# Two biases folded into their weights, with one added to every feature of the normalised rows

## The edit

In setup the bias of the query is spread over its weights: with s the column sums of wq, wq + (bq + 1 - s) / 256 takes its place. The feed-forward's weights, which were centred by their mean, are centred by their mean less bias / 256. In combine ScalarE adds one to every feature when it rounds the turned rows to their high half, and VectorE adds one when it makes the low half. A normalised row has mean zero, so the row plus one, times the new weights, gives product and bias. The second normalised rows were only scaled; they are now centred too, by a bias of ScalarE that a new operation on VectorE (mb, minus mean times scale) makes. The bias matmuls of psQ and psY are gone, that of psF stays. The core of the diff:

```diff
...
-                nc.vector.tensor_scalar(ffn_less[:], ffn_mean[:], -1.0 / D, None, ALU.mult).then_inc(ffn_centred, 1)
+
+                nc.vector.scalar_tensor_tensor(out=ffn_sum[:], in0=ffn_mean[:], scalar=-1.0, in1=ffn_b[:],
+                                               op0=ALU.mult, op1=ALU.add).then_inc(ffn_centred, 1)
                 dve.wait_ge(ffn_centred, 2)
+                nc.vector.tensor_scalar(ffn_less[:], ffn_sum[:], 1.0 / D, None, ALU.mult).then_inc(ffn_centred, 1)
+                dve.wait_ge(ffn_centred, 3)
...
+                dve.wait_ge(q_summed, 1)
+
+                nc.vector.scalar_tensor_tensor(out=q_mid[:], in0=psG[:, 0:D], scalar=-1.0, in1=b_q[:],
+                                               op0=ALU.mult, op1=ALU.add).then_inc(q_folded, 1)
+                dve.wait_ge(q_folded, 1)
+                for c in range(DC):
+                    nc.vector.scalar_tensor_tensor(out=mixq_b[:, c, :], in0=q_mid[:], scalar=1.0 / D,
+                                                   in1=mixq[:, c, :], op0=ALU.mult, op1=ALU.add).then_inc(q_folded, 1)
+                dve.wait_ge(q_folded, 1 + DC)
...
-                nc.vector.tensor_tensor(K.b_parts[:], b_high[:], b_low[:], ALU.add).then_inc(parts, 1)
-                K.mixq.fill(nc, dve, mixq[:], split, 0)
+                nc.vector.tensor_tensor(K.b_parts[:, 0, :], b_high[:], b_low[:], ALU.add).then_inc(parts, 1)
+                K.mixq.fill(nc, dve, mixq_b[:], split, 0)
...
+                for c in range(DC):
+                    mm = nc.tensor.matmul(psG[:, 0:D], all_ones[:], mixq[:, c, :], start=(c == 0), stop=(c == DC - 1))
+                mm.then_inc(q_summed, 1)
...
-                        nc.vector.tensor_tensor(xnT[st.s].low[:], psT[:], xnT[st.s].high[:], ALU.subtract
-                                                ).then_inc(S["Tl"], 1)
+                        nc.vector.scalar_tensor_tensor(out=xnT[st.s].low[:], in0=psT[:], scalar=1.0,
+                                                       in1=xnT[st.s].high[:], op0=ALU.add, op1=ALU.subtract
+                                                       ).then_inc(S["Tl"], 1)
...
-                        nc.vector.tensor_tensor(xmT[m.s].low[:], psM[:], xmT[m.s].high[:], ALU.subtract
-                                                ).then_inc(S["Ml"], 1)
+                        nc.vector.scalar_tensor_tensor(out=xmT[m.s].low[:], in0=psM[:], scalar=1.0,
+                                                       in1=xmT[m.s].high[:], op0=ALU.add, op1=ALU.subtract
+                                                       ).then_inc(S["Ml"], 1)
+                    if d.valid():
+                        d.wait(dve, S["rs"])
+                        d.wait_free(dve, S["xm"], HT)
+                        nc.vector.scalar_tensor_tensor(out=mb[d.s][:], in0=mv[d.s][:, :, 0], scalar=-1.0,
+                                                       in1=rs[d.s][:], op0=ALU.mult, op1=ALU.mult
+                                                       ).then_inc(S["mb"], 1)
...
-                def bias(to, row):
-
-                    nc.tensor.matmul(to, K.ones2[:], K.b_parts[:, row:row + 1, :].to_broadcast([P, HT, D]),
-                                     start=True, stop=False)
+                def bias(to):
+
+                    nc.tensor.matmul(to, K.ones2[:], K.b_parts[:].to_broadcast([P, HT, D]), start=True, stop=False)
...
-                        bias(psQ[q.s][:], 0)
                         for n in range(HT):
                             for c in range(DC):
                                 mm = split_matmul(nc, psQ[q.s][:, n, :], xnT[q.s], K.mixq,
                                                   (slice(None), c, slice(n * P, (n + 1) * P)), (slice(None), c),
-                                                  start=False, stop=(n == HT - 1 and c == DC - 1))
+                                                  start=(c == 0), stop=(c == DC - 1))
...
-                        bias(psF[:], 1)
+                        bias(psF[:])
...
-                        bias(psY[:], 2)
                         for n in range(HT):
                             for c in range(DC):
                                 mm = split_matmul(nc, psY[:, n, :], xmT[e.s], K.ffnT,
                                                   (slice(None), c, slice(n * P, (n + 1) * P)), (slice(None), c),
-                                                  start=False, stop=(n == HT - 1 and c == DC - 1))
+                                                  start=(c == 0), stop=(c == DC - 1))
...
-                        nc.scalar.copy(xnT[st.s].high[:], psT[:]).then_inc(S["Th"], 1)
+                        nc.scalar.activation(xnT[st.s].high[:], psT[:], ACT.Identity, bias=K.one[:]
+                                             ).then_inc(S["Th"], 1)
...
-                        nc.scalar.copy(xmT[m.s].high[:], psM[:]).then_inc(S["Mh"], 1)
+                        nc.scalar.activation(xmT[m.s].high[:], psM[:], ACT.Identity, bias=K.one[:]
+                                             ).then_inc(S["Mh"], 1)
...
-                        d.wait(act, S["rs"])
+                        d.wait(act, S["mb"])
                         d.wait_free(act, S["M"])
                         for n in range(HT):
-                            nc.scalar.activation(xm[d.s][:, n, :], x1[d.slot(4)][:, n, :], ACT.Copy,
-                                                 scale=rs[d.s][:, n:n + 1]).then_inc(S["xm"], 1)
+                            nc.scalar.activation(xm[d.s][:, n, :], x1[d.slot(4)][:, n, :], ACT.Identity,
+                                                 scale=rs[d.s][:, n:n + 1], bias=mb[d.s][:, n:n + 1]
+                                                 ).then_inc(S["xm"], 1)
...
```

More of the change, by code:

```diff
@@ L247, in setup @@
         b_k = t.sb("b_k", [P, D])
[L248 to L253, removed]
+        b_q = t.sb("b_q", [P, D])
+        q_mid = t.sb("q_mid", [P, D])
+        mixq_b = t.sb("mixq_b", [P, DC, D])
+        ffn_b = t.sb("ffn_b", [P, DC])
+        ffn_sum = t.sb("ffn_sum", [P, DC])
+        all_ones = t.sb("all_ones", [P, P])
+        b_rows = t.sb("b_rows", [P, D])
+        b_first = t.sb("b_first", [P, D])
+        b_second = t.sb("b_second", [P, D])
+        b_high = t.sb("b_high", [P, D], F32R)
+        b_round = t.sb("b_round", [P, D], F32R)
+        b_low = t.sb("b_low", [P, D])
         two_rows = t.sb("two_rows", [P, 1])
@@ L281, in setup @@
         skip_nat, skip_done, edge_zero = t.sems("skip_turned", "skip_done", "edge_zero")
+        ones_set, cols_copied, q_summed, q_folded = t.sems("all_ones_set", "cols_copied", "q_summed", "q_folded")
         sel_set, split, fills_set, edge_set, fills_out, n2m_copied, ffn_centred = t.sems(
@@ L303, in setup @@
             loads.append((tile[:], row_of(A[b]).to_broadcast([P, D])))
-        for n, b in enumerate(("L0_mix_bq", "L0_mix_bo", "L0_ffn_bias")):
-            loads.append((b_rows[:, n, :], row_of(A[b]).to_broadcast([P, D])))
+        for tile, b in ((b_q, "L0_mix_bq"), (b_rows, "L0_mix_bo")):
+            loads.append((tile[:], row_of(A[b]).to_broadcast([P, D])))
+        for c in range(DC):
+            loads.append((ffn_b[:, c:c + 1], A["L0_ffn_bias"][c * P:(c + 1) * P].rearrange("(p a) -> p a", a=1)))
         def units(v):
@@ L335, in _ @@
                 nc.gpsimd.memset(K.edgeT[:], 0.0).then_inc(edge_zero, 1)
+                nc.gpsimd.memset(all_ones[:], 1.0).then_inc(ones_set, 1)
+                nc.gpsimd.memset(K.one[:], 1.0).then_inc(ones_set, 1)
                 nc.gpsimd.memset(prev_i[:], -1).then_inc(edges_filled, 1)
@@ L403, in _ @@
                     nc.vector.tensor_copy(cols.rearrange("p u t -> p t u"),
-                                          ps[:, 0:T * NU].rearrange("p (t u) -> p t u", t=T))
+                                          ps[:, 0:T * NU].rearrange("p (t u) -> p t u", t=T)).then_inc(cols_copied, 1)
                 dve.wait_ge(weights_in, 16 * len(loads))
@@ L417, in _ @@
                 nc.vector.tensor_copy(K.sel_m[:], sel_m[:])
-                nc.vector.tensor_scalar(b_rows[:, 0, :], b_rows[:, 0, :], 1.0, None, ALU.add).then_inc(parts, 1)
+                nc.vector.tensor_scalar(b_q[:], b_q[:], 1.0, None, ALU.add).then_inc(parts, 1)
                 dve.wait_ge(parts, 1)
+                dve.wait_ge(q_summed, 1)
[6 more added lines that the diff above has]
+                dve.wait_ge(q_folded, 1 + DC)
                 nc.vector.tensor_scalar(b_first[:], b_rows[:], K.ident[:, 0:1], None, ALU.mult)
@@ L473, in _ @@
                 mm.then_inc(weights_turned, 1)
-                pe.wait_ge(ffn_centred, 2 + DC)
+                pe.wait_ge(ones_set, 2)
+                pe.wait_ge(cols_copied, 3)
+                for c in range(DC):
+                    mm = nc.tensor.matmul(psG[:, 0:D], all_ones[:], mixq[:, c, :], start=(c == 0), stop=(c == DC - 1))
+                mm.then_inc(q_summed, 1)
+                pe.wait_ge(ffn_centred, 3 + DC)
                 for i in range(DC):
```

(6 more changed lines are left out.)

## What the kernel has to compute

```python
xn = layernorm(x)                                   # no scale, no shift
x1 = x + gnn(xn, edge_attr, src, dst) + mixer(xn)
x2 = x1 + layernorm(x1) @ ffn_weight.T + ffn_bias

# mixer, 8 heads of 32, linear attention over all nodes
q = elu(xn @ wq + bq) + 1
k = elu(xn @ wk + bk) + 1
v = xn @ wv + bv
kv, k_sum = einsum("lhd,lhe->hde", k, v), sum(k, rows)
mixer = ((q @ kv) / (q . k_sum + 1e-6)) @ wo + bo
```

## The kernel as it stood

| | us |
|---|---|
| median of 3 runs | 3509.99 (3507.61 to 3518.74) |
| the profiled execution, its span | 3497.06, 3495.2 |
| busy in the whole span: PE, DVE, ACT, POOL | 3062.2, 2960.9, 1931.1, 2382.7 |
| busy in 2700 to 3300 us (combine): PE, DVE, ACT, POOL | 600.00, 590.69, 473.92, 453.74 |
| granted TensorE clock in that stretch | 1.00 |
| bias matmul in 2100 to 3300 us, mean of one: psF, psQ, psY | 0.484, 0.481, 0.394 |
| ScalarE's exponential of psQ with a bias, and its rounding of psT, mean of one | 0.688, 0.588 |
| half-units in 2100 to 3300 us (the exponential of psQ) | 168 times |

### Its profile

One profiled execution on the slowest core, in us unless ns is written; L12 is line 12 of the kernel. 1 busy time (PEld: TensorE's weight loads), 2 busy tenths in 40 slices (PEclk: granted clock), 3 DMA queues, 4 the chain that ended last, 5 costly groups with the idle time before them and its releaser, 6 DMA issues. The chain is left out here.

```text
span 3495.2 us, 82573 instructions
## 1 busy us (share of the span) xinstructions
PE 3062.2 (88%) x20325; PEld 2765.3 (79%) x20349; DVE 2960.9 (85%) x8073; ACT 1931.1 (55%) x4227; POOL 2382.7 (68%) x2687
## 2 busy tenths in 40 slices
PE   3777888799999999999246659999999999999999
PEld 2555666698888888888224449999999999999998
DVE  4666788688888888888777769999999999999998
ACT  2555666333323333223035558777777777777776
POOL 3767788677777777777123337777777777777775
PEclk9999999999999999999668989999999999999999
DMA  3999999765656665655149953333333333333432
GB/s 107 200 195 205 225 240 235 208 198 189 193 189 194 191 195 190 191 187 175 34 123 184 213 150 104 111 112 111 108 108 108 111 113 109 108 108 110 111 110 75
DMA packets 317926, 535.66 MB, mean 153 GB/s; under 512 B 72724, under 2 KB 141868, under 8 KB 317680
## 3 DMA queue, kind: packets, MB, share of 16 engines
q1 hardware_dynamic: 261428, 432.03, 44.9%
q0 software_dynamic: 56448, 103.06, 12.1%
HBM read 326.85 MB, written 208.03 MB: 153 GB/s over the span
## 5 line engine op out<-in xcount | busy, mean ns | idle before, releaser
L791 POOL DMA_INDIRECT at_kv<-kv_tab,at_idx x392 | 399.7, 1020 | 120.2 <-issue 119.2
L1437 POOL DMA_INDIRECT cb_ax<-run_tab,cb_last_edge x392 | 386.0, 985 | 132.1 <-issue 109.2
L797 POOL DMA_INDIRECT at_qd<-q_tab,at_idx x392 | 374.2, 955 | 119.6 <-issue 114.4
L998 ACT ACTIVATE at_ex<-at_z,minus_one 128x512 f32<-128x512 f32 x196 | 142.0, 724 | 428.3 <-DVE at_z L838 428.3
L960 PE MATMUL at_acc<-at_xn,at_phi 128*128 128x257 f32 x1568 | 372.2, 380 | 0.0
L225 POOL DMA_INDIRECT pos_tab<-pj_pos x294 | 300.0, 1020 | 79.9 <-issue 68.3
L179 PE MATMUL at_psK<-mixks_high,at_xnT_low 128*128 128x384 f32 x784 | 297.1, 379 | 41.4 <-DVE at_z L838 41.3
L960 PEld LDWEIGHTS at_acc<-at_xn,at_phi 128*128 128x128 f32 x1568 | 288.5, 190 | 32.5
L592 DVE TENSOR_TENSOR pj_pr<-pj_psP,b_kvqs 128x512 f32<-128x512 f32 (+1 forms) x392 | 191.1, 550 | 116.3 <-DMA q_tab<-pj_pr 115.3
L671 ACT ACTIVATE pj_xn<-pj_x,pj_mr 128x256 f32<-128x256 f32 x392 | 214.3, 596 | 114.4 <-DVE pj_mr L600 114.2
L180 PE MATMUL at_psK<-mixks_low,at_xnT_high 128*128 128x384 f32 x784 | 264.9, 338 | 0.0
(11 more groups left out here) (275 smaller groups left out, 11262.4 us busy)
## 6 DMA issues: line engine op xcount, KB each, us to landing
pj_x<-in_x_dram SPq DMA_DIRECT2D x98, 512.0 KB, 7.2
kv_tab<-pj_pr SPq DMA_DIRECT2D x98, 512.0 KB
at_x<-in_x_dram SPq DMA_DIRECT2D x98, 512.0 KB
cb_x<-in_x_dram SPq DMA_DIRECT2D x196, 256.0 KB, 3.2
out_dram<-cb_y SPq DMA_DIRECT2D x196, 256.0 KB
q_tab<-pj_pr SPq DMA_DIRECT2D x98, 256.0 KB
vj_tab<-at_vj SPq DMA_DIRECT2D x98, 256.0 KB, 2.2
skip_tab<-at_skip SPq DMA_DIRECT2D x98, 256.0 KB
```

Of the source, the lines that this page charges most:

```text
L791: nc.gpsimd.indirect_dma_start(out=kv[st.slot(6)][:, n, :], out_offset=None, in_=K.kv_tab[:, :], in_offset=bass.IndirectOffsetOnAxis(ap=id ...
L797: nc.gpsimd.indirect_dma_start(out=qd[st.slot(6)][:, n, :], out_offset=None, in_=K.q_tab[:, :], in_offset=bass.IndirectOffsetOnAxis(ap=idx ...
L1437: nc.gpsimd.indirect_dma_start(out=ax[st.slot(8)][:, n, 0, :], out_offset=None, in_=K.run_tab[:, :], in_offset=bass.IndirectOffsetOnAxis(a ...
```

## A guess before measuring

VectorE, nearly level with TensorE, was taken to bound combine: up to 21 us gained from its wait, about 16 us added by mb, the low halves adding nothing to 0.05 us each half-unit, most likely 5 us more: 3515 us, range 3488 to 3545.

## Timing with the edit

New time over old: 1.0304, so slower.

The change made the kernel slower: 3615.03 us median (3606.53 to 3628.04) against 3508.8 us before, a ratio of 1.0304 with a 95% interval of 1.0263 to 1.0344. The profiled execution took 3606.53 us, its span is 3604.8 us.

A forecast was written before the change was run, and what follows sets the result against it.

The forecast's parts named there:

- TensorE and VectorE stand almost level: In combine: TensorE busy throughout, VectorE waiting only 17.6 us in 1200 us, so a TensorE saving counts only as VectorE follows.
- some 6.5 us per half-unit: In combine: TensorE alone without the bias matmuls of psQ and psY, some 0.6 us less per half-unit.
- VectorE alone needs 7.04 us per half-unit: In combine: of 7.14 us per half-unit VectorE waits 0.105 us for psY, so the gain is at most 21 us.
- mb costs VectorE 0.08 us: In combine: the added small operation costs 0.08 us per half-unit, 16 us in all, up to 0.16 if its waits cost.
- The two low halves: In combine on VectorE: becoming scalar_tensor_tensor, which holds the engine 0.60 us like tensor_tensor, they add nothing to 0.05 us.
- ScalarE gets 0.1 us more in each of four activations: In combine: bias costs an estimated 0.1 us per activation; ScalarE has over 1 us per half-unit to spare.
- The set-up comes out even: In setup: small loads and two matmuls added, as much lost on VectorE's bias rows, nothing distinguishable from zero.
- The forecast of some 5 us more: In combine: VectorE then needs 7.12 to 7.25 us against 7.14, from 4 us less to 20 more, most likely 5 more.
- The way to the other side: In combine: mb hides behind 128x512 operations, VectorE stays at 7.04 us, time about 3492 us; chance of faster 0.20.

## Review

### Why the prediction was wrong

The main cause: the change added a VectorE operation of 128 x 2 elements (mb, minus mean times scale) with both inputs in SBUF, at a place in the round where GpSimd runs its 1.27 us subtraction of two SBUF tensors. It was held up until that subtraction ended, lasted 0.85 us and kept VectorE's next operation back by 0.77 us in the round that was read; in 194 of 196 half-units it ended 0.01 to 0.05 us after the subtraction. In the last two, with nothing on GpSimd, it took 0.16 us. VectorE already filled the round, so the last stage went from 1433.9 to 1551.4 us. With mb alone taken out (and the centring with it, so that the output is another) the kernel took 0.9841 of the time of before. With mb in place but GpSimd's operations swapped, so that a shorter one (0.72 us) stood beside it, mb fell to 0.298 us in the median and the kernel to 1.0027. With mb made of two operations that have one tensor input each, they took 0.24 us together and the kernel 1.0017. With mb freed of its dependence on GpSimd, but both inputs still in SBUF, it stayed at 0.836 us in the median.

The Trainium skill, "SBUF — State Buffer", section "Who interferes with whom", states that a VectorE instruction with two SBUF inputs contends with a GpSimd instruction that reads SBUF; its section "Summary: rules for kernel authors" adds that the one that issues second is blocked until the first ends. By that rule mb ends with the GpSimd operation that was running when it began, and the traces agree: 2703.32 against 2703.29 us with the change, 2905.31 against 2905.28 us with the operations swapped.

The steps of the prediction, in short, and what became of them:

- TensorE and VectorE stand almost level, and a saving on TensorE can be taken only as far as VectorE follows: right. TensorE came down to 536.84 of 600 us with the change, and nothing of it was gained while VectorE took longer. What TensorE alone would need, some 6.5 us per half-unit, was a little low: both biases were priced at 0.32 us, but psY's cost 0.24 (rows below, 2705.09 to 2705.33), so some 6.6 us is nearer, an estimate.
- VectorE alone needs 7.04 us per half-unit, so 0.105 us can be gained: mis-sized. Without mb its round was 6.97 us, against 7.14 before, and combine was 39.9 us shorter in place of the 21 us foreseen. The 0.105 us was recorded idle time only. In the round read before the change the operations that add psF (to x) and psY (to y) stood 0.70 us apart (2706.24 and 2706.94) with no idle time recorded; without mb they stand 0.59 apart. So part of the wait for psY was probably hidden by the overlap of the two instructions, where no idle time is booked.
- mb costs VectorE 0.08 us, at most 0.16, as its small neighbours ve and ge do: this is the step that failed. It cost 0.77 us. With that in place of 0.08 the prediction's own sum gives 7.04 + 0.77 = 7.81 us per half-unit, and 7.79 was measured. The neighbours have one tensor input each, and no long GpSimd operation ran beside them. Neither was asked of mb. The trace of before had both facts: GpSimd's subtraction ran there at 2704.88 to 2706.17 us, from just after the start of the operation (2704.77) behind which mb was put. The VectorE operations that already ran beside it (the low halves of xm and o, and qn) take their first input from PSUM, so none of them showed the cost. For an idle GpSimd the price of 0.08 was about right: the last two mb kept the next operation back by 0.11 and 0.08 us.
- The two low halves, now scalar_tensor_tensor, cost nothing to 0.05 us more: right, at nothing. From the low half of xm to the next operation is 0.54 us without mb, against 0.55 before.
- ScalarE gets 0.1 us more in each of four activations and has room: right. The rounding of psT went from 0.588 to 0.668 us, the scaling of xm from 0.496 to 0.594, and ScalarE then waited 239.3 us of 1200 for mb.
- The set-up comes out even: not separated by a run. Combine began at 2050.0 us after and 2057.9 us before, one trace each; in four traces on the other chip it began anywhere from 2088 to 2119 us, so these 8 us tell neither a gain nor a loss.

The rows of the kernel before on which this rests (start, us, engine, line, operation):

```profile
2704.77 0.63 DVE L1553 TENSOR_TENSOR cb_xmT_low<-cb_psM,cb_xmT_high 128x512 fp32r<-128x512 f32 x1
...
2704.88 1.29 POOL L1457 TENSOR_TENSOR cb_qnT_low<-cb_qnF,cb_qnT_high 128x512 fp32r<-128x512 f32 x1
...
2705.09 0.39 PE L1580 MATMUL cb_psY<-b_parts,ones 128*128 128x512 f32 x1
...
2705.32 0.68 DVE L1558 TENSOR_TENSOR cb_qn<-cb_psQ,cb_rn 128x512 f32<-128x512 f32 x1
2705.33 0.28 PE L179 MATMUL cb_psY<-ffnT_high,cb_xmT_low 128*128 128x256 f32 x1
...
2706.24 0.68 DVE L1499 TENSOR_TENSOR cb_x<-cb_x,cb_psF 128x512 f32<-128x512 f32 x1
...
2706.94 0.69 DVE L1503 TENSOR_TENSOR cb_y<-cb_x,cb_psY 128x512 f32<-128x512 f32 x1
```

The forecast of some 5 us more had the sign of the result by luck: with mb at its price of 0.08 us and the measured 6.97 us for the rest, the round would have been some 7.05 us (an estimate), shorter than the 7.14 of before. The slower kernel comes from the hold-up alone. The way to the other side, that VectorE gets its whole wait back and the kernel becomes faster, shows only with mb gone. Its 3492 us was mis-added: 0.105 us in 196 half-units is 21 us, so about 3489. And combine is 41% of the span before (1433.9 of 3495.2 us), where the prediction said about half.

### What to carry to other kernels

Before a small operation is put on a full VectorE, look up what GpSimd runs at that place in the timeline: with two SBUF inputs it may last until GpSimd's operation ends, whatever its size. Price it by an operation with inputs of the same kind beside the same neighbour, not by one of the same size. Where it can be written with one tensor input and a scalar per partition (0.24 us for two here), or read an input from PSUM as the low halves and qn do, or stand beside a shorter GpSimd operation, most of the cost goes.

### What the runs showed of the hardware that was not expected

The hold-up is booked as the duration of the held instruction, with no idle time and no wait in the profile: mb shows 0.85 us on VectorE, the same form 0.16 us in setup and the last two mb 0.16 us, and the engine counts as busy in 598.36 of 600 us.

Not each GpSimd operation holds VectorE for as long as its span shows. The gate, 128x256 with both inputs in SBUF, runs twice in a round (VectorE in the trace of the change):

```profile
2700.93 0.41 DVE L1513 CUSTOM_DVE_ANT_0 cb_gp<-cb_ax,gate_w 128x256 f32<-128x256 f32 x1
...
2701.43 0.39 DVE L1513 CUSTOM_DVE_ANT_0 cb_gp<-cb_ax,gate_w 128x256 f32<-128x256 f32 x1
```

The first began with GpSimd idle; the second began while GpSimd's power of 128 x 2 elements was booked (2701.29 to 2702.03), and was through in 0.39 us all the same. In the kernel whose mb read a constant tile in place of rs, and so didn't wait for it, the last three mb began 0.24 to 0.25 us into that power, whose span is 0.70 to 0.71 us, and took 0.15 us each. The Trainium skill, "SBUF — State Buffer", section "Summary: rules for kernel authors", has the second to issue blocked until the first finishes; here the measurement shows no such block behind that operation. Whether a GpSimd operation of few elements stops holding VectorE early, or its recorded span is too long, was not tried.
